# One level of Strassen's scheme on half of the contraction of a three-pass fp32 product

### Which function is being tuned?

```python
# x: (8, 512, 2048) f32; adapter_ids: (8,); length: (8,); weight: (16, 2048, 2048) f32; conv_w: (1, 1, 5)
w = weight[adapter_ids]
x = x + jnp.einsum('bsi,boi->bso', x, w)              # the product: contraction over i = 2048
mask = (jnp.arange(T)[None, :] < length[:, None])     # T = 2048
y = jnp.einsum('bet,bt->be', x, mask) / length[:, None]
yc = conv1d(y, conv_w, padding=2)                     # 5 taps along the 512 rows
return x + x * jax.nn.sigmoid(yc)[:, :, None]
```

### Which lines change?

The contraction is cut in two halves. One half (8 of 16 slices) is multiplied as before ("C" units); the other half goes through one level of Strassen's scheme in Winograd's form over a pair of chunks: x in four blocks of 256 rows x 512 contraction columns, the weight likewise in four blocks, seven products of block sums ("P" units, 1, 2, 5, 6, 3, 7, 4) in place of eight. There are now 16 pairs (8 batches x 2), each of 22 units of 1024 elements per partition. A unit is rounded by ScalarE into a ring of three buffers and split by GpSimd, or by VectorE for four units of the 22. VectorE makes the sums T1 to T4 of the weight's blocks and S1 to S4 of x's, and adds nine accumulators of 128 x 1024 to x1. The loads are of 1 MB pieces (512 columns in a row, was 256), in three buffers; all four pieces of a chunk are turned before its first unit is rounded. Row sums of full chunks move to ScalarE, and VectorE takes the masked sum for the chunk with the end of the length alone. All programs are unrolled, and the separate program of the last chunk (tile by tile) is gone.

```diff
+ORDER = [("C", 0, 0), ("C", 0, 1), ("C", 0, 2), ("C", 0, 3), ("P", 2, 0), ("P", 2, 1),
+         ("P", 1, 0), ("P", 1, 1), ("P", 5, 0), ("P", 5, 1), ("C", 1, 0), ("P", 6, 0), ("P", 6, 1),
+         ("C", 1, 1), ("P", 3, 0), ("P", 3, 1), ("P", 7, 0), ("P", 7, 1), ("C", 1, 2), ("C", 1, 3),
+         ("P", 4, 0), ("P", 4, 1)]
+RING = 3
+ON_DVE = [("P", 1, 0), ("P", 1, 1), ("P", 5, 0), ("P", 5, 1)]
+        raw = [sb(f"raw{i}", [P, ZS, ROWS]) for i in range(RAWS)]
...
# loads (SP)
-            load_half(x_piece(0), 0, x_at(0, 0))
...
+            load_x(0, 0)
...
+            for z in range(1, ZS):
+                load_x(0, z)
+                load_w(0, 0, z, adapter)
...
# VectorE
+            def turn_chunk(n, c):
+
+                if c == 1:
+                    dve.wait_ge(lo_pool, pool_los(n, ("C", 0, 3)))
+                    if n > 0:
+                        dve.wait_ge(t_made, ts_made(n - 1, 4, 1))
+                elif n > 0:
+                    dve.wait_ge(lo_pool, pool_los(n - 1, ("C", 1, 3)))
+                    dve.wait_ge(t_made, ts_made(n - 1, 4, 1))
+                for z in range(ZS):
+                    turn_w(n, c, z)
...
+            def make_t(n, r, v):
+                to, a, c = {1: (0, 2, 0), 2: (0, 3, 0), 3: (2, 3, 2), 4: (3, 1, 0)}[r]
+                nc.vector.tensor_tensor(wblk_half(to, v), wblk_half(a, v), wblk_half(c, v),
+                                        ALU.subtract).then_inc(t_made, 1)
...
+            def add(n, name, acc, h, c, after=None):
...
+                nc.vector.tensor_tensor(part_of, psum[:, acc], part_of, ALU.add).then_inc(acc_read, 1)
...
# ScalarE
+            def round_w(n, u):
+                g = unit(n, u)
+                if g >= RING:
+                    act.wait_ge(unit_used, g - RING + 1)
+                if u[0] == "C":
+                    act.wait_ge(turned, 2 * (PIECE[("w", n, u[1], ZS - 1)] + 1))
...
+                nc.scalar.copy(ring_hi[:, g % RING, :], unit_source(u)).then_inc(hi_ready, 1)
...
+            row_sum(N - 1, 0, 1, "b21")
+            open_gate(B - 1)
+            for p in range(PAIRS):
+                for h in (1, 0):
+                    for t in range(2 * h, 2 * h + 2):
+                        scale(p, t)
+                    store(B - 1, p, h)
...
# GpSimd
+            def lo_w(n, u):
+                g = unit(n, u)
+                pool.wait_ge(hi_ready, g + 1)
+                nc.gpsimd.tensor_tensor(ring_lo[:, g % RING, :], unit_source(u),
+                                        ring_hi[:, g % RING, :].bitcast(F32), ALU.subtract).then_inc(lo_pool, 1)
...
# TensorE: 3 passes, two row tiles of a product, two slices of a unit
+                    for h in range(2):
+                        rows = slice(h * P, (h + 1) * P)
+                        for j in range(2):
+                            w_hi = ring_hi[:, g % RING, j * ROWS:(j + 1) * ROWS]
+                            nc.tensor.matmul(psum[:, acc, h, :], xs[:, hi, 2 * v + j, rows], w_hi,
...
+                            nc.tensor.matmul(psum[:, acc, h, :], xs[:, lo, 2 * v + j, rows], w_hi,
...
+                    wait_lo(n, u)
...
+                            mm = nc.tensor.matmul(psum[:, acc, h, :], xs[:, hi, 2 * v + j, rows],
+                                                  ring_lo[:, g % RING, j * ROWS:(j + 1) * ROWS],
```

More of the change, by code:

```diff
@@ new lines, in lora_gate_program @@
+    w_v = weight.rearrange("a (m z c b) (q i) -> a m z q b c i", m=CHUNKS, z=ZS, b=BLK, q=QUADS)
+    res_v = x.rearrange("n (h t p) (r j) -> n r h p t j", h=2, p=P, r=PAIRS)
+    out_v = out.rearrange("n (h t p) (r j) -> n r h p t j", h=2, p=P, r=PAIRS)
+    pieces = []
+    for z in range(ZS):
+        pieces += [("x", 0, z), ("w", 0, 0, z)]
+    for n in range(N):
+        pieces += [("w", n, 1, z) for z in range(ZS)]
+        if n % PAIRS == PAIRS - 1 and n + 1 < N:
+            pieces += [("x", n // PAIRS + 1, z) for z in range(ZS)]
+        if n + 1 < N:
+            pieces += [("w", n + 1, 0, z) for z in range(ZS)]
@@ new lines, in lora_gate_program, with unit, used, dve_los @@
+    PIECE = {name: s for s, name in enumerate(pieces)}
+    def unit(n, u):
+        return UNITS * n + UNIT[u]
+    def used(n, u):
+        return unit(n, u) + 1
+    def dve_los(n, u):
+        return len(ON_DVE) * n + ON_DVE.index(u) + 1
+    def pool_los(n, u):
+        before = sum(v not in ON_DVE for v in ORDER[:UNIT[u] + 1])
+        return (UNITS - len(ON_DVE)) * n + before
+    def reads(n, name):
+        return len(READS) * n + READS.index(name) + 1
+    def x_his(b, what):
+        return len(X_HI) * b + X_HI.index(what) + 1
@@ L68, in sem @@
             return ctx.enter_context(nc.semaphore(name))
[L70 to L75, removed]
+        with nc.sbuf_tensor("xs32", [P, 14, 4, HALF], F32) as xs32:
+            pass
+        xs = sb("xs", [P, 14, 4, HALF], F32R)
+        xc_hi = sb("xc_hi", [P, 8, ROWS], F32R)
+        xc_lo = sb("xc_lo", [P, 8, ROWS], F32R)
+        ring_hi = sb("ring_hi", [P, RING, 2 * ROWS], F32R)
+        ring_lo = sb("ring_lo", [P, RING, 2 * ROWS], F32R)
+        wblk = sb("wblk", [P, 4, 4, ROWS])
+        wcl = sb("wcl", [P, 8, ROWS])
+        raw = [sb(f"raw{i}", [P, ZS, ROWS]) for i in range(RAWS)]
         x1 = sb("x1", [P, ST, D])
         column = sb("column", [P, ROWS])
-        masked = sb("masked", [P, 2, ROWS], BF16)
-        distance = sb("distance", [P, 3, P])
+        junk = sb("junk", [P, 4, HALF], BF16)
         band = sb("band", [P, 3, P])
@@ L112, in lora_gate_program, with area32, area, x_staged @@
         scaled = sem("scaled")
[L113 to L123, removed]
-        block = ctx.enter_context(nc.Block())
[L128 to L143, removed]
+        stored = [[sem(f"stored{p}{h}") for h in range(2)] for p in range(PAIRS)]
+        block = ctx.enter_context(nc.Block())
+        def area32(a):
+            return xs32[:, a].rearrange("p j r -> p (j r)")
+        def area(a):
+            return xs[:, a].rearrange("p j r -> p (j r)")
+        def x_staged(u):
+            return area32(u)
+        def chunk_cols(n, c):
+            m = PAIRS * (n % PAIRS) + c
+            return slice(m * ROWS, (m + 1) * ROWS)
+        def wblk_half(slot, v):
+            return wblk[:, slot, 2 * v:2 * v + 2, :].rearrange("p j o -> p (j o)")
+        SLOT_OF = {2: 1, 1: 0, 5: 0, 6: 0, 3: 3, 7: 2, 4: 3}
+        def unit_source(u):
+            if u[0] == "C":
+                return wcl[:, 2 * u[2]:2 * u[2] + 2, :].rearrange("p k o -> p (k o)")
+            return wblk_half(SLOT_OF[u[1]], u[2])
         @block.sync
@@ L156, in load_half @@
[L156 to L164, removed]
@@ L180, in start_batch @@
[L180 to L192, removed]
@@ L196, in _ @@
+            def adapter_of(b):
+                return sp.value_load(ids[0:1, b:b + 1], min_val=0, max_val=ADAPTERS - 1)
+            load_x(0, 0)
             sp.wait_ge(ids_loaded, 16)
             adapter = adapter_of(0)
[L198 to L221, removed]
+            load_w(0, 0, 0, adapter)
+            for z in range(1, ZS):
+                load_x(0, z)
+                load_w(0, 0, z, adapter)
+            for n in range(N):
+                b, p = n // PAIRS, n % PAIRS
+                for z in range(ZS):
+                    load_w(n, 1, z, adapter)
+                if p == 0:
+                    load_residual(b, 0)
+                if p == PAIRS - 1 and n + 1 < N:
+                    for z in range(ZS):
+                        load_x(b + 1, z)
+                    adapter = adapter_of(b + 1)
+                if n + 1 < N:
+                    for z in range(RAWS):
+                        load_w(n + 1, 0, z, adapter)
+                if p == 0:
+                    load_residual(b, 1)
+                if n + 1 < N:
+                    for z in range(RAWS, ZS):
+                        load_w(n + 1, 0, z, adapter)
@@ L235, in prepare_lengths @@
                 chain(nc.vector.memset(mean[:, :], 0.0))
[L236 to L239, removed]
+                chain(nc.vector.memset(weigh[:, :, :], 0.0))
+                chain(nc.vector.tensor_copy(len_f[:, :], len_i[:, :]))
@@ new lines, in prepare_lengths @@
+                chain(nc.vector.reciprocal(len_inv[:, :], len_f[:, :]))
+                chain(nc.vector.tensor_scalar(start_f[:, :], len_f[:, :], float(ROWS), float(ROWS),
+                                              ALU.is_gt, ALU.mult))
+                for m in range(2, CHUNKS):
+                    chain(nc.vector.tensor_scalar(len_rel[:, :], len_f[:, :], float(m * ROWS), float(ROWS),
+                                                  ALU.is_gt, ALU.mult))
+                    chain(nc.vector.tensor_tensor(start_f[:, :], start_f[:, :], len_rel[:, :], ALU.add))
@@ L345, in batch_chunks, with turn @@
-            def batch_chunks(b):
-                for m in range(1, CHUNKS):
-                    turn_chunk(b, m)
-                    finish_chunk(b, m - 1)
-            turn_first(0, first=True)
```

(281 more changed lines are left out.)

513 lines of the change are left out of this document (284 added, 229 removed).

### What does the profiler show before the change?

How to read it: one execution, slowest core, us unless ns; L and a number is a source line. 1 busy time by engine, 2 the same in 40 slices (tenths; PEclk the granted TensorE clock), 3 DMA queues, 4 the chain that set the end, 5 groups by cost and what they waited for, 6 DMA issues and landing times.

```text
span 1431.6 us, 19355 instructions
## 1 busy us (share of the span) xinstructions
PE 1402.4 (98%) x6204; PEld 1161.7 (81%) x6204; DVE 713.6 (50%) x1190; ACT 486.0 (34%) x790; POOL 660.4 (46%) x520
## 2 busy tenths in 40 slices
PE   5999999999999999999999999999999999999997
PEld 4888888888888888888888888888888888888885
DVE  5755645266542565426554364544446355462631
ACT  3332325143351333523235222352223432251411
POOL 3566425284252732546325563255533465352830
PEclk9999999999999999999999999999999999999999
DMA  9898268984589856897668976589766896569702
GB/s 198 167 243 156 60 118 176 293 168 86 117 211 256 161 102 117 231 242 142 115 115 252 214 152 116 116 269 198 143 117 117 266 200 121 117 147 285 155 1 117
DMA packets 210006, 235.44 MB, mean 164 GB/s; under 512 B 6690, under 2 KB 178722, under 8 KB 209442
## 3 DMA queue, kind: packets, MB, share of 16 engines
q1 hardware_dynamic: 194450, 202.40, 67.9%
q10 hardware_dynamic: 15504, 32.51, 6.0%
HBM read 201.33 MB, written 33.55 MB: 164 GB/s over the span
## 4 chain that ended last, share of the span: by engine, by line
PE 95%; issue 3%; POOL 2%; ACT 0%; DVE 0%; POOLq 0%
PE psum L468 32%; PE psum L469 31%; PE psum L470 31%; POOL w_lo L442 2%; ACT x L424 0%; PE psum L477 0%; PE psum L478 0%; PE psum L476 0%; DVE masked L311 0%; DVE x L301 0%; PE psum L487 0%; PE psum L486 0%; PE psum L485 0%; POOLq L441 0%; POOL distance L432 0%
## 5 line engine op out<-in xcount | busy, mean ns | idle before, releaser
L442 POOL TENSOR_TENSOR w_lo<-turned,w_hi 128x512 fp32r<-128x512 f32 x512 | 659.0, 1316 | 717.9 <-ACT w_hi L371 717.9
L468 PE MATMUL psum<-w_hi,x_hi 128*128 128x512 f32 x2048 | 798.8, 390 | 18.4 <-DVE x_lo L276 17.8
L469 PE MATMUL psum<-w_lo,x_hi 128*128 128x512 f32 x2048 | 797.6, 389 | 0.0
L470 PE MATMUL psum<-w_hi,x_lo 128*128 128x512 f32 x2048 | 797.4, 389 | 0.0
L259 DVE STREAM_TRANSPOSE turned<-raw 128x512 f32<-128x512 f32 x640 | 435.0, 700 | 667.2 <-DMA raw<-weight 292.2
L371 ACT CAST w_hi<-turned 128x512 fp32r<-128x512 f32 x512 | 316.3, 620 | 616.0 <-DVE turned L259 614.9
L468 PEld LDWEIGHTS psum<-w_hi,x_hi 128*128 128x128 f32 x2048 | 385.1, 188 | 98.6 <-POOL w_lo L442 18.8
L470 PEld LDWEIGHTS psum<-w_hi,x_lo 128*128 128x128 f32 x2048 | 385.0, 188 | 80.4
L469 PEld LDWEIGHTS psum<-w_lo,x_hi 128*128 128x128 f32 x2048 | 385.1, 188 | 78.9
L371 ACT CAST x_hi<-turned 128x512 fp32r<-128x512 f32 x128 | 79.7, 623 | 215.2 <-DVE turned L259 215.2
L311 DVE SCALAR_TENSOR_TENSOR masked<-column,len_f,x 128x512 bf16<-128x512 f32 x128 | 114.8, 913 | 0.1
(11 more groups left out here) (30 smaller groups left out, 31.7 us busy)
## 6 DMA issues: line engine op xcount, KB each, us to landing
raw<-weight SPq DMA_DIRECT2D x248, 512.0 KB, 10.7
x<-x SPq DMA_DIRECT2D x32, 1024.0 KB, 8.5
out<-x ACTq DMA_DIRECT2D x31, 1024.0 KB, 6.0
raw<-x SPq DMA_DIRECT2D x56, 512.0 KB, 7.5
raw<-x SPq DMA_DIRECT2D x16, 256.0 KB, 6.3
raw<-weight SPq DMA_DIRECT2D x16, 256.0 KB, 7.4
out<-x SPq DMA_DIRECT2D x1, 1024.0 KB, 4.0
len_i<-lengths ACTq DMA_DIRECT2D x1, 4.0 KB, 2.9
```

Source lines behind the costliest of these rows:

```text
L442: nc.gpsimd.tensor_tensor(w_lo[:, k, :], turned_w(m, k)[:, :], w_hi[:, k, :].bitcast(F32), ALU.subtract).then_inc(w_lo_ready, 1)
L468: nc.tensor.matmul(acc, x_hi[:, k, rows], w_hi[:, k, :], start=(k == 0), stop=False)
L469: nc.tensor.matmul(acc, x_hi[:, k, rows], w_lo[:, k, :], start=False, stop=False)
L470: return nc.tensor.matmul(acc, x_lo[:, k, rows], w_hi[:, k, :], start=False, stop=(k == SLICES - 1))
```

### What were the times without the change?

| what | value |
|---|---|
| time, median of 3 executions | 1436.47 us (1434.94 to 1438.6) |
| profiled execution, its own time | 1433.38 us |
| profiled execution, its span | 1431.6 us |
| busy share of the span | PE 98%, PEld 81%, DVE 50%, ACT 34%, POOL 46% |
| bytes over the span | HBM read 201.33 MB, written 33.55 MB |

### What happened to the run time?

The edit cost 5.8% of the run time.

The changed kernel takes 1519.81 us (median of 4 executions, 1518.39 to 1522.59) beside 1436.38 us for the kernel before: a ratio of 1.0582, with a 95% interval of 1.0561 to 1.0602. It is 83 us slower, although TensorE has 384 matmuls fewer.

The account below looks back on a forecast made before the run. TensorE was taken to bound the kernel, busy throughout with one matmul every 0.2254 us. 1436 - 87 + 26 + 12 + 24 = 1411 us, taken as 1405 for fewer fixed costs; range 1375 to 1448 us.

Parts of the forecast that it names:

- Fewer matmuls: On TensorE's path over the whole kernel: 16 x 24 = 384 matmuls fewer, 87 us saved.
- The start: Before the first matmul: x and the first chunk, 8.4 MB, loaded and turned by about 44 us, not 18: 26 us more.
- The end: After the last product: add, row sums, gate, scalings and store untiled, 22 us where 10 were left: 12 us more.
- Stalls: In between, at feeder handoffs to TensorE: 1.5 us put on each pair, 24 us in all.
- handoffs between the engines: Strongest way to the other side: handoffs cost 4.5 us per pair, not 1.5, about 1455 us; chance of slower 0.18.
- fixed cost of operations: Operations of double size have one fixed cost instead of two, so the sum 1411 was taken as 1405 us.
- at most 1.4 us doubled: VectorE's operations per pair, bounded by twice the half-size durations: at most 37 x 1.4 = 52 us.
- the sum was made over a pair and a batch: VectorE's load: at most 52 us per pair, some 20 operations more per batch for x, about 130 us of 162.
- three pieces ahead: At VectorE's turning of the next chunk, after the last C unit's split: loads run three pieces ahead; no separate size given.

### Why was the prediction wrong?

The forecast was 1405 us and faster; measured were 1519.8 us, 83 us above before. The main cause is that VectorE's sums and splits with two inputs in SBUF and GpSimd's splits hold each other up: where two of them meet, the one that comes second waits for the other, and VectorE's take up to 3.4 us in place of 1.2, GpSimd's up to 3.5 us in place of 2.4. The change put 288 such operations of 128 x 1024 on VectorE, and 98 of them were held up; with operations of one input and the same 1.2 us in their places, order and waits unchanged, the kernel took 1420.8 us, 99 us less. The second cause is late loads: with three load buffers for the four pieces of a chunk, VectorE waits 126 us for pieces. With loads of a quarter of the bytes the kernel took 1463.1 us, 57 us less. With both out of the way it took 1381.0 us, and TensorE had 4.1 us of gaps where the changed kernel had 110.4.

Point by point:

- Fewer matmuls, 87 us: right. 5760 in place of 6144 at an unchanged 0.227 us are 87.2 us.
- The start, 26 us later, since x and a whole chunk have to be loaded and turned: right. The first matmul stands at 46.2 us where it stood at 17.8 us, +28.4.
- The end, 12 us longer: a little too much, 8.1 us.
- Stalls, 1.5 us a pair or 24 us: the step that failed. Gaps, the matmuls at half clock behind them and the rest grew by 137 us, 8.6 us a pair. The forecast named this side, as handoffs between the engines of 4.5 us a pair with 1455 us, and still had only half of it. It also took 6 us off its sum for the fixed cost of operations, which were fewer and larger; where no other engine held them up they were shorter (a transpose of twice the size took 1.2 us, not 1.4), but no run shows that this took 6 us off the path.

Two things were wrong in that step. The first is a duration: VectorE's two-input operations were sized from the split of x in the kernel before, 718 ns for 128x512, so at most 1.4 us doubled. That operation ran 128 times, and all but 8 times without GpSimd in its way. In the changed kernel the same kind took 1.77 us in the mean for the sums T of the weight's blocks, 2.88 us for the sums S of x's, 2.1 to 2.2 us for the splits of x and 1.32 us for VectorE's splits of the weight. The trace of before did hold a sign of it. The masked sums of VectorE, which also read two SBUF tensors, stand in its lines with a mean of 913 ns and a median of 740 (the two other lines have ns at least, at the median and at most):

```profile
L311 DVE SCALAR_TENSOR_TENSOR masked<-column,len_f,x 128x512 bf16<-128x512 f32 x128 | 114.8, 913 | 0.1
L311 DVE SCALAR_TENSOR_TENSOR masked<-column,len_f,x x128: 734/740/2474, 81.1 to 1420.8; 128x512 bf16<-128x512 f32 x128
L276 DVE TENSOR_TENSOR x_lo<-turned,x_hi x128: 647/676/1474, 16.2 to 1263.6; 128x512 fp32r<-128x512 f32 x128
```

A mean a quarter above the median is an operation that now and then waits for someone: all 25 masked sums of over 900 ns, and all 8 splits of over 900 ns, ran beside an operation of GpSimd.

The second is that the sum was made over a pair and a batch. Busy for 74% of the time, VectorE has time enough in total (1117 us busy in a span of 1518), but it is not idle where it counts. The first pair of a batch has three of the four sums S, two splits of x and the turning of the second chunk ahead of VectorE's first split of the weight, and there TensorE stood for 2.7 to 8.4 us each time. Such a pair took 14.7 us more than its matmuls need, the second pair of a batch 3.9 us more. With one-input operations in the work on x alone, once per batch, 68 us came back, with such operations in the work on the weight alone, in every pair, only 17 us, although the hold-ups in it were 79 of 193 us. The loads were counted as "three pieces ahead", with no time for the fourth. That one is issued when the first is turned; where VectorE waited for it, it took 7.4 us at the median from issue to landing, and VectorE turns the second and third in 4.6.

The clock was not in the forecast at all. It fell behind the stalls and cost 28.7 us in matmuls at twice the distance (0.427 us against 0.227). It needed no cure of its own: in the kernel with 4.1 us of gaps it did not fall again until the last matmul. Stalls are thus dearer than their own length, here by a quarter (28.7 beside 110.4 us).

### What carries over to other kernels?

A change that takes work from the bounding engine and gives sums and splits to the others is to be costed by who can run beside whom. Two-input operations of VectorE and GpSimd on SBUF tensors held each other up for their whole length here, so where they can meet they are to be added up as if on one engine. Additions with one input in PSUM were not held up (144 of them, 1.23 us at most); to write the sums in that way was not tried. Look in the old profile for groups whose mean stands above their median. And when the feeders are in a fixed order, sum their work up to each handoff, not over the whole period: first up to the one behind the turn of a batch, and with the load of the last piece in the sum.

### What did the runs show of the hardware?

- Two-input SBUF operations of VectorE and GpSimd excluded each other for whole instructions (128 x 1024, fp32): 1.2 us became up to 3.4, and 2.4 up to 3.5. Block transposes, reductions of one input and additions with one input in PSUM, at 1.2 us each (1.25 at most), were never held up, and with them in the place of the 288 GpSimd's splits took 2.43 us in the mean.
- TensorE's granted clock went from 2.4 to 1.2 GHz behind gaps of a few us, and the starts of its matmuls were then 0.427 us apart in place of 0.227. In the kernel without hold-ups and late loads, whose gaps sum to 4.1 us, the first seven matmuls (3 us) still came at the distance of 1.2 GHz, and from there to the last one it stayed at 2.4 GHz.
